# One-column ScalarE operations with Exp and Sqrt placed ahead of the second attention and of the third normalisation, and a later start for a GpSimd addition

## The edit

ScalarE gets two further activations of one column each, an Exp behind "norm2" and a Sqrt behind the last exponentials of the second attention. They read one column of the identity matrix and write a new buffer, table_in, that nothing reads; it is placed last among buffers of the attention, so that no other moves. GpSimd starts x_fb when VectorE has counted xq_ready to 3 (the last of the rounded values is written), and VectorE waits for x_fb directly ahead of its use.

```diff
--- before.py
+++ after.py
@@ -166,7 +166,7 @@
         m = n - SECOND_LAG
         if n >= PAIRS:
             if n == PAIRS:
-                steps += [("hi2", n - 1), ("drain", 1)]
+                steps += [("hi2", n - 1), ("drain", 1), ("table", ACT.Sqrt)]
             steps += [("av2", m, 0), ("av2", m, 1), ("norm2h", m)]
             steps += ffn_weights(("w1", "w2", "h1", "w3"), OUT_RING) if n == PAIRS else []
             continue
@@ -232,7 +232,7 @@
 
 
 PLAN = prepare() + first_heads() + [("item", "wq", (0,), "D", WIDE_RING), ("norm1",)] \
-    + quant() + [("norm2",)] \
+    + quant() + [("norm2",), ("table", ACT.Exp)] \
     + second_heads() + output(1) + [("norm3",)] + ffn() + [("norm4",)]
 
 
@@ -353,6 +353,7 @@
         w_qk = sb("w_qk", [P, 4, 2, P], F32, att)
         qkT_hi = sb("qkT_hi", [P, 2, 2 * P], F32R, att)
         qkT_lo = sb("qkT_lo", [P, 2, 2 * P], F32R, att)
+        table_in = sb("table_in", [P, 1], F32, att)
         att.close()
 
         bv_parts, bv_hi = q_hi[1], q_lo[1]
@@ -644,8 +645,8 @@
                                                     ALU.subtract).then_inc(pl_done, 1)
                 elif step[0] == "norm1":
 
-                    pool.wait_ge(x_dve, 1)
                     pool.wait_ge(x_act, 1)
+                    pool.wait_ge(xq_ready, 3)
                     nc.gpsimd.tensor_tensor(x_fb[:, :, :], x_tok[:, :, :], fb_bc[:, :].unsqueeze(1).to_broadcast([P, TB, P]),
                                             ALU.add).then_inc(residual_ready, 1)
                 elif step == ("scale", 1):
@@ -1037,6 +1038,10 @@
                             act.wait_ge(second_turned(n, BIG, e), 16 * (n // 2))
                         nc.scalar.activation(part_of(n, BIG, e, 0), place, ACT.Exp, scale=-1.0, bias=bias).then_inc(ph_act, 1)
                     nc.scalar.activation(place, place, ACT.Exp, scale=-1.0, bias=bias).then_inc(exp_done, 1)
+                elif step[0] == "table":
+
+                    act.wait_ge(consts, 3)
+                    nc.scalar.activation(table_in[:, 0:1], ident[:, 0:1], step[1])
                 elif step[0] == "bias_parts":
 
                     nc.scalar.activation(bv_hi[:, :], bv_bc[:, :], copy).then_inc(bias_hi, 1)
@@ -1127,6 +1132,7 @@
                 elif kind == "ql":
                     r = slice(4 * w[0], 4 * w[0] + 4)
                     link(tt(z_tok[:, r, :], z_tok[:, r, :], ws_bc[:, :].unsqueeze(1).to_broadcast([P, 4, P]), ALU.mult))
+                    dve.wait_ge(residual_ready, 1)
                     link(tt(z_tok[:, r, :], z_tok[:, r, :], x_fb[:, r, :], ALU.add))
                 elif kind == "fw":
                     name, rows, col = w
@@ -1316,7 +1322,6 @@
                            ALU.add, ALU.subtract).then_inc(xq_ready, 1)
 
                     dve.wait_ge(xq_ready, 3)
-                    dve.wait_ge(residual_ready, 1)
                 elif kind == "norm2":
                     layernorm(2, z_tiles, x_tiles, (5, 6, 7))
```

## The program it belongs to

```python
x = layernorm(x + attn0(x))      # causal, 16 heads of 64, softmax
x = layernorm(x + ffn0(x))       # int8-like matmul: x rounded per row, weights int8
x = layernorm(x + attn1(x))      # causal, softmax with a ghost term in the sum
x = layernorm(x + ffn1(x))       # silu(w1 x) * (w2 x), gelu, gelu, w3

# ffn0, with x of 128 columns
x_scale = maximum(max(abs(x)), 1e-6) / 127
x_q = clip(round(x / x_scale), -128, 127)
out = (x_q @ weight_q.T) * x_scale * weight_scale + bias

# layernorm
(x - mean(x)) / sqrt(var(x) + 1e-5)
```

## Baseline

| | value |
|---|---|
| median of 3 runs | 418.69 us |
| span of the profiled execution (core 0, the slowest) | 422.9 us |
| spans of the eight cores | 408.0 to 422.9 us |
| PE, DVE, ACT, POOL busy | 333.3, 294.2, 290.9, 232.8 us |
| granted TensorE clock, whole span, core 0 | 0.862 |
| granted clock, 254 to 264, 264 to 272, 272 to 288 us | 0.56, 0.50, 0.53 |
| granted clock, 288 to 370 us, 370 to 392 us | 0.77, 0.84 |

### One profiled run, no edit

One profiled execution on the slowest core, in us unless ns is written; L12 is line 12 of the kernel. 1 busy time (PEld: TensorE's weight loads), 2 busy tenths in 40 slices (PEclk: granted clock), 3 DMA queues, 4 the chain that ended last, 5 costly groups with the idle time before them and its releaser, 6 DMA issues.

```text
span 422.9 us, 10393 instructions; the slowest of 8 cores (408.0 to 422.9 us)
## 1 busy us (share of the span) xinstructions
PE 333.3 (79%) x3825; PEld 269.6 (64%) x3825; DVE 294.2 (70%) x757; ACT 290.9 (69%) x428; POOL 232.8 (55%) x202
## 2 busy tenths in 40 slices
PE   2767889888888978898969962285889999978593
PEld 1544567666666766676769961154657777877583
DVE  1477898988788988888845557935657788744632
ACT  2369899998999989998932135227658888953532
POOL 3008489797978998899960122003357777860000
PEclk9969899999999999998969885557678888888698
DMA  5333699899999999999999010173446999790000
GB/s 158 86 63 78 149 192 200 198 195 227 183 192 211 207 166 234 214 225 231 208 225 233 17 51 0 46 227 39 109 102 130 164 159 156 171 177 1 2 0 12
DMA packets 215409, 59.62 MB, mean 141 GB/s; under 512 B 204736, under 2 KB 213824, under 8 KB 215360
## 3 DMA queue, kind: packets, MB, share of 16 engines
q1 hardware_dynamic: 215360, 58.96, 71.4%
HBM read 8.49 MB, written 0.13 MB: 20 GB/s over the span
## 4 chain that ended last, share of the span: by engine, by line
PE 47%; DVE 15%; ACT 15%; issue 8%; DMA 7%; POOL 6%; DVEq 0%; SPq 0%; POOLq 0%; ACTq 0%
PE big L830 6%; DMA pT_job<-hl_job 5%; PE small L669 4%; POOL hl_job L628 4%; ACT p_job L1029 4%; PE small L760 3%; PE big L883 3%; PE small L671 3%; PE small L670 3%; PE big L675 3%; PE av L837 3%; ACT hl_job L1027 2%; PE av L838 2%; PE av L839 2%; DVE p_job L1157 2%
## 5 line engine op out<-in xcount | busy, mean ns | idle before, releaser
L628 POOL TENSOR_TENSOR hl_job<-p_job,hl_job 128x128 f16<-128x128 f32 (+7 forms) x128 | 160.3, 1289 | 32.8 <-DVE hl_job L1283 17.5
L1029 ACT ACTIVATE p_job<-p_job,neg_max 128x128 f32<-128x128 f32 (+7 forms) x128 | 92.1, 763 | 0.8 <-DVE neg_max L1157 0.8
L643 POOL TENSOR_TENSOR hl_two<-probs,hl_two 128x1024 f16<-128x1024 f32 (+1 forms) x32 | 52.8, 1652 | 45.4 <-ACT probs L1039 44.0
L1157 DVE CUSTOM_DVE_ANT_0 p_job<-big,mask 128x1024 f32<-128x1024 f32 (+3 forms) x64 | 64.7, 1019 | 10.7 <-PE big L830 10.1
L1027 ACT ACTIVATE hl_job<-p_job,neg_max 128x1024 f16<-128x1024 f32 (+3 forms) x64 | 62.9, 983 | 7.9 <-DVE neg_max L1157 5.9
L837 PE MATMUL av<-v_all,pT_job 128*128 128x65 f16 x576 | 61.4, 196 | 8.1 <-DMA pT_job<-hl_job 8.0
L837 PEld LDWEIGHTS av<-v_all,pT_job 128*128 128x128 f16 x576 | 53.7, 98 | 20.9 <-issue 19.0
L838 PE MATMUL av<-v_all,pT_job 128*128 128x64 f16 x576 | 61.1, 197 | 0.0
L839 PE MATMUL av<-v_all,pT_job 128*128 128x65 f16 x576 | 60.8, 195 | 0.0
L839 PEld LDWEIGHTS av<-v_all,pT_job 128*128 128x128 f16 x576 | 54.4, 100 | 0.0
L838 PEld LDWEIGHTS av<-v_all,pT_job 128*128 128x128 f16 x576 | 54.3, 99 | 0.2
(11 more groups left out here) (336 smaller groups left out, 890.8 us busy)
## 6 DMA issues: line engine op xcount, KB each, us to landing
h_nat<-in_L_ffn_h_w SPq DMA_DIRECT2D x2, 1024.0 KB, 10.0
pT_job<-hl_job SPq DMA_TRANSPOSE x64, 4.8
w_qk<-in_L_attn_Wqkv_w SPq DMA_DIRECT2D x2, 512.0 KB, 6.2
w_nat<-in_L_ffn_w_w SPq DMA_DIRECT2D x3, 256.0 KB, 4.1
x_tok<-in_x SPq DMA_DIRECT2D x2, 256.0 KB, 4.4
w_qk<-in_L_attn_wq SPq DMA_DIRECT2D x8, 64.0 KB, 4.0
w_qk<-in_L_attn_wk SPq DMA_DIRECT2D x8, 64.0 KB, 4.0
w_vo<-in_L_attn_wv SPq DMA_DIRECT2D x1, 512.0 KB, 6.8
```

The costliest lines, as they stand in the source:

```text
L628: nc.gpsimd.tensor_tensor(hl_of(n, e)[:, WIDTH + columns.start:WIDTH + columns.stop], p_of(n, e)[:, columns], hl_of(n, e)[:, columns], ALU ...
L643: nc.gpsimd.tensor_tensor(part_of(n, size, e, 1), probs_of(n, size, e), part_of(n, size, e, 0), ALU.subtract).then_inc(pl_done, 1)
L1029: nc.scalar.activation(place, place, ACT.Exp, scale=-1.0, bias=bias).then_inc(exp_done, 1)
L1157: nc.vector.tensor_tensor_reduce(out=p_of(n, e)[:, columns], in0=(big, small)[size][e][:, 0:keys], in1=mask[:, S - keys:S], scale=-SCALE, ...
```

## Measured

The kernel took 413.51 us, the median of 4 runs (412.74 to 420.08), against 418.76 us before, the median of 4 (417.19 to 422.54).

The account below looks back on a forecast made before the run. The prediction held the kernel bound, where the change acts, by a chain of small steps between engines, no engine being full. Savings of 1.0, 1.1 and 1.3 us sum to 3.4; less 0.3, it forecast 415.6 us, range 413.6 to 418.0.

Parts of the forecast that it names:

- The scale beside GpSimd's addition: Ahead of the second attention: q_scale's extra 0.99 us comes from running together with x_fb; starting x_fb later saves 1.0 us.
- The Exp load: Table load, 1.28 us on the chain at 287.61, moves behind norm2 into ScalarE's 1.27 us wait; saves about 1.1 us.
- The overrun: Behind norm2, load and one-column activation, about 1.5 us, exceed ScalarE's 1.27 us gap by some 0.2 us.
- May swallow some; I take off 0.3: Second attention, 82 us at granted clock 0.77, may absorb some of the first two savings; 0.3 us taken off.
- the strongest way to the other side: Second attention: TensorE's queue absorbs earlier exponentials, clock falls 0.77 to 0.75, about 418.4 us; chance of within 0.5%: 0.23.
- The Sqrt load: Table load, 1.28 us at 391.04 before norm3's square root, moves into ScalarE's idle 3.35 us before 374.85; saves 1.3 us.

## Review

### Why the prediction fell short: two terms too small, and a shorter wait of TensorE that kept its clock up

**The main cause.** The change took three pieces out of the chain of small steps, 0.99 us for the scale and 1.42 for each of the two table loads, 3.8 us together; these are called the bare terms below. On top, the early Exp cut a wait of TensorE in the first round of the second attention (a round is one pair of heads) from 3.5 to 2.2 us. After the long wait the granted clock fell from 1.00 (2.4 GHz) to 0.50 (1.2 GHz) on all 18 cores seen that had a mean clock of 0.90 or more and no early Exp; after the short one it fell on 5 of the 16 such cores with it. The first round became 1.49 us shorter on average (14.38 to 12.89 us). Over many executions of the kernels before and after, cores at a mean clock of 0.90 or more took 413.27 us (29 executions) and 408.22 us (6), 5.05 ± 0.60 less if cores are taken as independent and ± 0.96 if only executions are. So by the times about 1.2 us lies beyond the bare terms, with an error of 0.6 to 1.0, and by the traces 1.5 us in the first round alone. The slowest core's median moved by 5.25.

**The scale beside GpSimd's addition: right.** The forecast put the excess time of the 128x8 scale (1.17 us on the chain against 0.18 for a like operation) down to its running together with the addition, and gave 1.0 us. With the addition moved away the scale took 0.17 us, and the stretch around it 0.98 to 0.99 us less, on all cores of every kernel that had this edit. On core 0 before, the addition ran from 255.8 to 258.1 us and the scale from 257.0 to 258.2, so it ended with the addition, as an instruction does that waits for it. The reduction in front of it, 1.22 us beside the addition, took the same without it. The Trainium skill, page "SBUF — State Buffer", section "Who interferes with whom", says that VectorE and GpSimd share a port pair that one instruction holds to its end, that tensor_scalar can be in a mode that needs it, and that tensor_reduce never is; both agree with these numbers, the scale being a tensor_scalar and the reduction a tensor_reduce.

**The Exp load: the mechanism right, the direct size too small.** The forecast was 1.1 us, 1.28 for the load less 0.2 for overrunning its new gap. Taken out from between two activations the load gave 1.42 us, as the overlap of 0.12 us between them comes back, which the forecast left out. The overrun, put at 0.2, was almost free: the first copy of the transposes started 0.16 us later and the stretch up to the first key copy was 0.03 us longer in all.

**"May swallow some; I take off 0.3": the step that failed.** The forecast let the second attention absorb part of the early gain, and named as the strongest way to the other side that TensorE's queue absorbs it and the clock falls. The runs showed the opposite sign. Nothing in the forecast's sum stood for a shorter wait of TensorE keeping the clock up. From the first key copy of the second attention to its last exponential the full-clock cores took 88.36 us without the early Exp and 85.20 with it, 3.16 less. Of these, 1.42 are the load and 1.49 the first round. About 0.3 lie before the first Exp, where cores fall in three groups (10.0 to 10.4, 11.4 to 11.7, 12.7 to 12.9 us without the early Exp, each 1.3 to 1.5 less with it), and they are told apart by when the clock rises; more cores were in the best group with it (9 of 16, against 4 of 18). Whether that shift is the change's or chance stays open. That the clock is the cause and no companion was shown by filling the wait with 12 useless matmuls in the kernel before: the Exp load stayed, the clock stayed at 1.00 on all eight cores, the first round became 12.3 us, and the mean core gained 2.66 ± 0.43 us. Some 0.7 us of that came in the second round, where the clock then stayed up on four cores of the eight. With the wait filled in both kernels, the change is worth 3.16 ± 0.59 us, near the bare 3.8. That the early Exp kept the clock by the shorter wait, and not by starting the stage's exponentials earlier in some other way, rests on these two kernels; no run shortened the wait to 2.2 us alone. The Trainium skill, page "TensorE: Matmul & The Clock Gate", section "Loop structure matters more than you think", says that a long wait between matmuls lets the clock drop and the next ones run at the lower rate; the train behind the wait shows it, 0.63 us a matmul against 0.39.

The rows for this were there before the change: the idle time of 3.25 us in front of a train on core 0, and 3.5 on others, with the clock at 0.50 behind it. Core 0 of the kernel before, PE's timeline and a stretch (after the busy times: granted clock, DMA share, GB/s):

```profile
294.03 0.79 PE L669 MATMUL av<-wvT_lo,xT_hi 128*128 128x512 f32 x1 [3.25 <-DVE qkT_lo L1071]
294.62 0.63 PE L670 MATMUL av<-wvT_hi,xT_lo 128*128 128x512 f32 x1
```

```profile
294.00:296.00 2.00, 1.97 (x5) 1.59 (x6) 0.75 (x1) 0.02 (x1) 1.40 (x1) 0.50 1.65 205
```

The forecast used the clock as a mean over 82 us (0.77, on a core granted at most 0.81 there), in which a fall of some 4 us cannot be seen.

**The Sqrt load: right, 0.1 us small.** Forecast 1.3 us. The square root of the third normalisation came 1.42 us earlier relative to its variance (1.71 to 0.29 us), with the load in idle time ahead of it. Alone, this edit took 1.73 ± 0.36 us from the mean core.

**How sure the sizes are.** With the Exp alone the mean core gained 1.90 ± 0.40 us, less than the 2.5 to 3.5 us expected with the clock effect, and not clear of the bare 1.42. The two kernels with the wait filled are clear of their rivals: 2.66 ± 0.43 us is far from nothing, and 3.16 ± 0.59 us is 3.1 errors from the 5 us that would be left if the clock were only a companion. The whole change's 5.05 us by itself is not clear of the bare 3.8, with its error of 0.60 to 0.96 us. The share of the Exp alone in time is known only roughly, as which cores keep the clock changes from execution to execution.

### What to carry to other kernels

A load or wait taken off the chain can be worth more than its length, by what it does to the clock of the matmuls behind TensorE's wait: look at TensorE's own waits one by one, with the granted clock in short stretches before and behind each, not at the mean of a stage. A function table can be fetched ahead by a one-column activation in an idle place, once between the last use of the old table and the first of the new; here only copies ran in between, and the gain was the load plus the overlap of two activations. An operation that is many times longer than its like, and ends with another engine's instruction, is probably waiting for it; move the other one into the idle time ahead of the reader of its result, and see whether the short time comes back.

### What the hardware showed that was not expected

- Spare matmuls made a kernel faster: 12 in a wait of 3.5 us gave 2.66 ± 0.43 us of the mean core, and left the clock at 1.00.
- The length of a wait alone does not settle the clock in this kernel. A wait of 2.2 us in the first round brought it down on 5 of 16 cores, and one of 2.2 us before the same kind of train in the second round on all 16 of them. In the first round the eleven that kept it had been granted 0.95 to 1.00 from 8 to 6 us ahead of the wait's end, the five that lost it 0.55 to 0.64; why this goes together is open.
- That second fall is still in the kernel after: its second round takes 13.9 to 14.0 us, and 12.4 on the cores of other kernels where the clock stayed up. No run filled that wait.
- Cores at 0.81 come in pairs (0 and 1, 2 and 3, 6 and 7) through the second attention, in the kernel before 0 and 1 while 2 and 3 of their die had 1.00, and needed 89.5 to 95.4 us there where cores at 1.00 needed 83.4 to 90.2. The Trainium skill, page "TensorE: Matmul & The Clock Gate", section "Why this matters for your kernels", names a 13/16 clock with several cores of a die busy; 0.81 is that ratio, in pairs of cores here.
